# A transformer layer with routed experts: the end of attention reordered on three engines, two more fillers and longer ones at its end, and GpSimd drained between its transfers

## The chip, the cores and the metric

One core of a Trainium2 chip runs the whole program in one launch. The metric is the device time of one execution in microseconds. Before the change, three runs gave 194.4, 195.96 and 196.88, with a median of 195.96.

## The reference

Four images of 64x64 pixels become 256 tokens each, through three patch levels and a fusing product, and a class token stands ahead of them: 4 x 257 tokens of 192 numbers. One layer follows:

```python
h = h + attn(layernorm(h))      # 8 heads of 24, softmax over 257 keys, then w_proj and b_proj
h = h + ffn(layernorm(h))

route = softmax(x @ router_w + router_b)                 # 8 experts
max_prob, max_ind = route.max(-1), route.argmax(-1)
out = sum over e of where(max_ind == e, (silu(x @ w1[e]) * (x @ w2[e])) @ w3[e], 0)   # hidden size 512
out = out.astype(bfloat16) * max_prob
```

Each token goes through the one expert that its router picks. All is float32 except the cast of the experts' output.

## The kernel before, in words

Every engine has its own list of instructions, written out by hand in one block; semaphores alone order the engines among each other.

**Attention.** Heads are worked on in pairs (16 steps), groups of four heads share a tile (8 groups, two for each image). A step has TensorE's `attention(step)` (scores of one pair, and the turned scores of an earlier pair), VectorE's maxima of the scores, and ScalarE's `exps` of the turned ones. The key of the class token takes a chain of its own for each group n: VectorE `class_key_max` (L1428), GpSimd `class_key_over` (L592), ScalarE `class_key_exps` (L1157), then TensorE's `turn_maxes` ("nt", L820) and VectorE's `queries_over` (L1434), on which the turned scores of the group wait. A list, `PLAN`, says which other work each engine does in a step. `values(n)` multiplies the exponentials of a group with its values; `finish_group(n)` on VectorE (L1440 to L1443) divides by the sums and gives `ot_ready`.

**From attention to the experts.** For each image b: `first_residual` and `project` on TensorE put h plus the projection into PSUM; `second_residual` on VectorE (L1451 to L1459) takes mean and variance; `row_deviations` on GpSimd (L515) raises the variance to the power -0.5; `choose` on VectorE (L1469 to L1481) makes the logits and picks the expert; `route_exps` on ScalarE (L1170, L1175) takes the exponentials for the probability, and `keep_rows` (L1068) copies the rows out of PSUM; `rank` on TensorE counts the places of the tokens within their experts; `place_rows` and `keep_probs` on VectorE (L1489 to L1499) finish a row's target and its probability. Then `send_rows` on GpSimd scatters the rows, 128 in one indirect transfer (L564), to a table in HBM. The fourth image and the four class tokens (b = 3 and 4) make one last tile set. When the last of nine scatters has landed, SyncE starts to load the table back.

**Experts.** Ten slots of 128 rows follow: one for each expert, and two for the rows that did not fit there (how many such slots there are is read from the data). In each, VectorE normalises (L1592, L1593), TensorE turns (L980) and multiplies upwards (8 matmuls of 512 columns), ScalarE and VectorE make the gate and the product (L1229, L1599), TensorE turns again (L1032) and multiplies downwards, VectorE adds the row itself (L1608), and GpSimd scatters the result to the output, `slot_out` (L618). That scatter names an upper bound of the row numbers, so that empty rows are dropped. `all_out` waits until the last two have landed, and then the block ends: each engine runs a drain and all meet.

**Fillers.** `keep_warm(n, dst)` issues n float32 products of 512 columns whose result nobody reads; each appears as two matmuls in the trace. Five of them (10 matmuls) stand between `count` and the first slot.

Of the kernel before, what the change touches and what calls it, by code (L numbers as in the profile page):

```python
# [32 lines left out]
B = 4  # L33
# [4 lines left out]
S = N + 1  # L38
# [9 lines left out]
GROUPS = B * G  # L48
# [65 lines left out]
def build(nc, pix0, runs0, pix1, pix2, idx, idx_row, lwt, wft, bf, cls_tok, wqk, wv, wqt, wproj, wpt, rw, rb, wup, w3,  # L114
          consts, grids, interp2, out):
    with ExitStack() as ctx:
# [8 lines left out]
        def carve(at, *shape, of=area):  # L125

            n = 1
            for size in shape[1:]:
                n *= size
            names = " ".join("abcd"[:len(shape) - 1])  # L130
            sizes = dict(zip("abcd", shape[1:]))
            return of[0:shape[0], at:at + n].rearrange(f"p ({names}) -> p {names}", **sizes), at + n
# [7 lines left out]
        bank = [psum[:, i, :] for i in range(8)]  # L140
# [127 lines left out]
        y, at = carve(at, P, 2, C)  # L268
# [65 lines left out]
        END = STEPS - 2  # L334
# [29 lines left out]
        SPARE = {task: bank[RING[i % len(RING)]] for i, task in enumerate(in_ring)}  # L364
# [128 lines left out]
        def key_step(n):  # L493

            return max(n, 2 * n - 1)
# [11 lines left out]
        def _(pool):  # L507
# [43 lines left out]
            def token_scores(t, m):  # L551

                pool.tensor_scalar(h1_x[0:m, t, :], tok_x[0:m, t, 0:E], std1[0:m, t:t + 1], None, ALU.mult)\
                    .then_inc(h1x_ready, 1)

            pool.wait_ge(wvx_ev, 1)
            pool.wait_ge(rstd1_ready, 1 + B)
            then(pool.tensor_tensor(std1[:, 0:CLS], mv1[:, 0:CLS, 1], rstd1[:, 0:CLS], ALU.mult))
# [53 lines left out]
            send_rows(3)  # L612


            def slot_out(s):
                i = s % 2
                pool.wait_ge(y_ready, s + 1)
                pool.indirect_dma_start(out=out, out_offset=bass.IndirectOffsetOnAxis(ap=y_row[:, i:i + 1], axis=0),  # L618
                                        in_=y[:, i, :], in_offset=None, bounds_check=B * S - 1,
                                        oob_is_err=False).then_inc(y_out[i], 16)  # L620

            def all_out(s):
# [10 lines left out]
        def _(pe):  # L633
# [3 lines left out]
            def keep_warm(n, dst):  # L637

                for _ in range(n):
                    mm(dst, ident, k[:, 0:512], True, True)  # L640
# [224 lines left out]
            def values(n):  # L865

                b, g = divmod(n, G)
                pe.wait_ge(pt_ready, max(EXPED_AT[head] for head in range(HG * n, HG * (n + 1))) + 1)
                pe.wait_ge(v_ev, HALVES * (b + 1))
                pe.wait_ge(cp_ev, b + 1)  # L870
                free = n if VALUES[n - 1] is VALUES[n] else n - 1
                if free > 0:
                    pe.wait_ge(ot_ready, free)
                dst = VALUES[n]
                for j in range(HALVES):
                    for q in range(HG):
                        h = g * HG + q
                        mm(dst[q * HP:(q + 1) * HP, 0:S], v_sb[:, b, j, h, :], pt[:, h, j, :], j == 0, False)
                for q in range(HG):
                    last = mm(dst[q * HP:(q + 1) * HP, 0:S], vcls[:, g, q * HP:(q + 1) * HP], qa[:, n, :], False, True)  # L880
                last.then_inc(pv_mm, 1)

            def first_residual(b, dst):

                t, n, m = tiles(b)
                pe.wait_ge(h1x_ready, 1 + min(t + n, CLS))
                mm(dst[0:m, 0:n * CE], ident[0:m, 0:m], hx[0:m, t:t + n, :].rearrange("p i c -> p (i c)"), True, False)

            def project(b, dst):
                if b < B:  # L890
                    pe.wait_ge(ot_ready, G * (b + 1))
                n = HALVES if b < B else 1
                for i in range(n):
                    for g in range(G):
                        lhs, m = (ot[:, b, g, i * P:(i + 1) * P], P) if b < B else (ot[:, :, g, N], B)
                        last = mm(dst[0:m, i * CE:(i + 1) * CE], lhs, wproj_sb[:, g, :], False, (i, g) == (n - 1, G - 1))
                last.then_inc(proj_mm, 1)

            def rank(b, dst):

                t0, n = routed_tiles(b)
                out = dst[:, 0:n * E]
                mm(out, one_bf[0:1, :], base_bf[:, 0:n, :], True, False)
                for t in range(t0):
                    mm(out, one_bf[:, :], chosen[:, t, :].unsqueeze(1).broadcast_to([P, n, E]), False, False)
                pe.wait_ge(chosen_ready, b + 1)
                for t in range(t0, t0 + n):
                    m, at = (P, (t - t0) * E) if t < CLS else (B, (t - t0) * E)
                    last = mm(dst[:, at:at + E], tri_bf[0:m, :], chosen[0:m, t, :], False, t == t0 + n - 1)
                    for i in range(t - t0 + 1, n):  # L910
                        mm(dst[:, i * E:(i + 1) * E], one_bf[:, :], chosen[:, t, :], False, False)
                last.then_inc(rank_mm, 1)
# [46 lines left out]
            spare("ct", B - 1)  # L959
            values(GROUPS - 3)  # L960
            attention(STEPS - 1)
            first_residual(2, SPARE["pj", 2])
            values(GROUPS - 2)
            pe.wait_ge(rows_ready, 2)
            rank(1, SPARE["rk", 1])
            values(GROUPS - 1)
            project(2, SPARE["pj", 2])
            for b in (3, 4):
                first_residual(b, SPARE["pj", b])
            for b in (3, 4):  # L970
                project(b, SPARE["pj", b])
            rank(2, SPARE["rk", 2])
            rank(3, SPARE["rk", 3])
            count(0, SPARE["cn", 0])
            keep_warm(5, bank[4][:, :])

            def slot_turn(s):
                pe.wait_ge(xn3_ready, s + 1)
# [82 lines left out]
        def _(act):  # L1061
# [104 lines left out]
            def route_exps(b, _):  # L1166

                t, n = routed_tiles(b)
                act.wait_ge(top_ready, b + 1)
                act.activation(ntop[:, 0:n], top[:, 0:n, 0], ACT.Copy, scale=-1.0).then_inc(ntop_ready, 1)  # L1170
                act.wait_ge(ntop_ready, b + 1)
                if b:
                    act.wait_ge(prob_ready, b)
                for i in range(n):
                    act.activation(prob_e[:, i, :], logits[:, i, :], ACT.Exp, bias=ntop[:, i:i + 1],  # L1175
                                   accum_out=prob_s[:, i:i + 1]).then_inc(pexp_ready, 1)
# [10 lines left out]
            def tasks(plan):  # L1187
                for kind, n in plan:
                    if kind in work:
                        work[kind](n, SPARE[kind, n])  # L1190
# [9 lines left out]
            def all_exps(step):  # L1200
                for pair in exped[step]:
                    exps(2 * pair)
                    exps(2 * pair + 1)

            for step in range(END):
                all_exps(step)
                tasks(PLAN[step])
                for n in range(GROUPS):
                    if step == key_step(n):
                        class_key_exps(n)  # L1210


            all_exps(STEPS - 2)
            all_exps(STEPS - 1)
            route_exps(1, None)
            keep_rows(2)
            keep_rows(3)
            route_exps(2, None)
# [38 lines left out]
        def _(dve):  # L1257
# [178 lines left out]
            def finish_group(n):  # L1436

                b, g = divmod(n, G)
                dve.wait_ge(pv_mm, n + 1)
                then(dve.transpose(turn[:, :], VALUES[n][:, 0:N]))  # L1440
                then(dve.reciprocal(inv[:, :], turn[:, DEN:N:HP]))
                then(dve.transpose(factor[:, 0:N], inv[:, :].unsqueeze(2).broadcast_to([P, N // HP, HP])))  # L1442
                dve.tensor_tensor(ot[:, b, g, :], VALUES[n][:, 0:S], factor[:, :], ALU.mult).then_inc(ot_ready, 1)  # L1443
# [41 lines left out]
            def place_rows(b, src):  # L1485

                t, n = routed_tiles(b)
                dve.wait_ge(rank_mm, b + 1)
                dve.tensor_tensor(place[:, 0:n, :], src[:, 0:n * E].rearrange("p (i e) -> p i e", i=n),  # L1489
                                  chosen[:, t:t + n, :], ALU.mult).then_inc(place_ready, 1)  # L1490
                dve.wait_ge(place_ready, b + 1)
                with nc.allow_low_precision(reason="sums of one whole number below 2 ** 14 and zeros"):
                    dve.tensor_reduce(pos_i[:, t:t + n], place[:, 0:n, :], AX_X, ALU.add).then_inc(pos_ready, 1)

            def keep_probs(b):

                t, n = routed_tiles(b)
                dve.wait_ge(pexp_ready, PEXP[b])
                dve.reciprocal(rows[:, t:t + n, C + 2], prob_s[:, 0:n]).then_inc(prob_ready, 1)  # L1499
# [66 lines left out]
            class_turned(B - 1, SPARE["ct", B - 1])  # L1566
            finish_group(GROUPS - 3)
            place_rows(1, SPARE["rk", 1])
            finish_group(GROUPS - 2)
            keep_probs(1)  # L1570
            finish_group(GROUPS - 1)
            second_residual(2, SPARE["pj", 2])
            second_residual(3, SPARE["pj", 3])
            choose(2, None)
            second_residual(4, SPARE["pj", 4])
            place_rows(2, SPARE["rk", 2])
            keep_probs(2)
# [152 lines left out]
```

## Time and profile before

| | us |
|---|---|
| median of three runs (lowest, highest) | 195.96 (194.4, 196.88) |
| the profiled execution, its own time | 195.34 |
| its span, first to last instruction | 193.4 |
| TensorE busy in the span | 172.1 |
| VectorE, ScalarE, GpSimd busy | 101.5, 68.7, 52.9 |

The profiled execution lasted 1.9 us longer than the span it shows, and 0.62 us less than the median. "Busy" counts work that an engine executes and leaves out waits, register moves, branches and drains, which its sequencer runs. The start of the span to about 40 us is patches and tokens, then attention until about 117 us, the router until 131 us, and the experts until 188 us. The page's row of the granted TensorE clock shows 9 (nearly full speed) in 36 of 40 slices; those that begin at 116.0, 120.9, 130.5 and 188.6 us show 8, 5, 7 and 7.

### The profile page before, as it was taken

How to read it: one execution, taken by the hardware profiler on the slowest of the kernel's cores; microseconds unless marked ns; L12 is line 12 of the kernel's file. 1: busy time of each engine (PE TensorE's matmuls, PEld its weight loads, DVE VectorE, ACT ScalarE, POOL GpSimd, SP SyncE). 2: the span in 40 equal slices, each digit the busy share in tenths (PEclk: the TensorE clock that was granted, in tenths of full speed). 3: DMA queues.
4: the chain of work that ended last, by engine and by line, in shares of the span. 5: the costliest groups of instructions: out<-in, count | busy, mean ns of one | idle time of the engine just before them, and what ended most of it. 6: DMA issues, size and time to landing. Idle time of an engine off the chain costs nothing. (4 is left out here: it accounts for less than half of the span.)

```text
span 193.4 us, 3469 instructions
## 1 busy us (share of the span) xinstructions
PE 172.1 (89%) x1196; PEld 115.5 (60%) x1196; DVE 101.5 (52%) x337; ACT 68.7 (36%) x189; POOL 52.9 (27%) x80
## 2 busy tenths in 40 slices
PE   7999999989979999999998994768899999999830
PEld 3989896777748666667656562413366666655420
DVE  6889345493764666567777477711233333332300
ACT  2130123136456364344555513501233333333300
POOL 6877774141100110011041043620011111111240
PEclk9999999999999999999999998597999999999997
DMA  5971100499999999994010000112214995000000
GB/s 188 279 180 16 6 5 4 134 272 272 256 269 211 244 415 404 412 409 186 3 43 0 3 21 21 64 42 57 51 42 124 371 382 234 14 20 20 20 21 15
DMA packets 18095, 27.71 MB, mean 143 GB/s; under 512 B 2251, under 2 KB 14141, under 8 KB 18074
## 3 DMA queue, kind: packets, MB, share of 16 engines
q1 hardware_dynamic: 16258, 24.68, 42.2%
q0 software_dynamic: 1632, 2.07, 4.0%
q10 hardware_dynamic: 184, 0.69, 1.0%
q8 instruction: 12, 0.20, 0.5%
q14 instruction: 9, 0.07, 0.1%
HBM read 18.51 MB, written 9.11 MB: 143 GB/s over the span
## 5 line engine op out<-in xcount | busy, mean ns | idle before, releaser
L635 PE MATMUL psum<-wup_sb,area 64*128 64x512 f32 (+1 forms) x64 | 26.0, 657 | 0.6 <-ACT area L1068 0.6
L1414 DVE TENSOR_REDUCE nmax<-psum 128x2 f32<-128x512 f32 x32 | 20.4, 685 | 9.3 <-PE psum L635 9.3
L618 POOL DMA_INDIRECT out<-area,y_row x10 | 9.9, 992 | 51.1 <-DVE area L1608 51.1
L509 POOL DMA_INDIRECT area<-pix,idx_sb x22 | 21.4, 971 | 7.2 <-issue 6.0
L1151 ACT ACTIVATE area<-psum 128x512 f32<-128x512 f32 x32 | 17.1, 598 | 15.6 <-PE psum L635 15.6
L1068 ACT ACTIVATE area<-psum 128x256 f32<-128x256 f32 (+5 forms) x26 | 12.8, 494 | 20.4 <-PE psum L980 13.1
L635 PE MATMUL psum<-heads,wqk_sb 96*128 96x257 f32 (+1 forms) x80 | 19.5, 371 | 0.7 <-ACT heads L1068 0.5
L635 PE MATMUL psum<-heads 32*128 32x256 f32 x256 | 18.5, 399 | 0.9 <-DVE nmax L1414 0.7
L1599 DVE TENSOR_TENSOR area<-area,psum 128x512 f32<-128x512 f32 x10 | 6.9, 687 | 23.3 <-ACT area L1229 16.1
L635 PE MATMUL psum<-w_sb,wup_sb 128*128 128x192 f32 x80 | 17.2, 366 | 0.0
L635 PEld LDWEIGHTS psum<-heads,wqk_sb 96*128 96x128 f32 x80 | 12.9, 189 | 6.1 <-issue 4.0
L635 PEld LDWEIGHTS psum<-wup_sb,area 64*128 64x128 f32 (+1 forms) x64 | 8.3, 195 | 12.1 <-issue 11.2
L635 PEld LDWEIGHTS psum<-heads 32*128 32x128 f32 x256 | 11.9, 183 | 5.7 <-issue 5.3
L635 PEld LDWEIGHTS psum<-w_sb,wup_sb 128*128 128x128 f32 x80 | 14.8, 214 | 0.9 <-issue 0.9
L592 POOL TENSOR_TENSOR over<-nm_pad,tok_x 128x8 f32<-128x8 f32 x8 | 1.6, 205 | 40.8 <-DVE nm_pad L1428 40.8
L564 POOL DMA_INDIRECT routed_rows<-rows,pos_i x9 | 8.9, 991 | 12.7 <-DVE rows L1499 8.6
L1229 ACT ACTIVATE area<-psum 128x512 f32<-128x512 f32 x10 | 6.0, 597 | 16.8 <-PE psum L635 16.8
L635 PE MATMUL psum<-w_sb,area 128*128 128x192 f32 x64 | 11.7, 326 | 0.0
L635 PEld LDWEIGHTS psum<-w_sb,area 128*128 128x128 f32 x64 | 10.2, 190 | 0.0
L1293 DVE TENSOR_TENSOR w_sb<-psum,w_sb 128x384 f32<-128x384 f32 x10 | 5.5, 554 | 8.6 <-PE psum L635 8.6
L635 PE MATMUL psum<-heads,area 128*64 128x192 f32 (+2 forms) x64 | 9.0, 471 | 0.7 <-ACT area L1068 0.7
L635 PE MATMUL psum<-area,heads 128*32 128x257 f32 x128 | 9.0, 386 | 0.0
(182 smaller groups left out, 270.6 us busy)
## 6 DMA issues: line engine op xcount, KB each, us to landing
routed_rows<-empty SPq DMA_DIRECT2D x8, 882.0 KB, 13.2
wup_sb<-wup SPq DMA_DIRECT2D x8, 768.0 KB, 14.1
w_sb<-w SPq DMA_DIRECT2D x8, 384.0 KB, 16.0
heads<-wup SPq DMA_DIRECT2D x4, 768.0 KB, 5.1
heads<-w SPq DMA_DIRECT2D x4, 384.0 KB, 5.9
area<-routed_rows SPq DMA_DIRECT2D x8, 98.0 KB, 1.9
k<-consts ACTq DMA_DIRECT2D x1, 660.5 KB
wqk_sb<-wqk SPq DMA_DIRECT2D x1, 384.0 KB, 5.5
```

The costliest lines, as they stand in the source:

```text
L509: pool.indirect_dma_start(out=dst, out_offset=None, in_=src, in_offset=bass.IndirectOffsetOnAxis(ap=idx_sb[:, col:col + 1].bitcast(U32), a ...
L564: pool.indirect_dma_start(out=scratch, out_offset=bass.IndirectOffsetOnAxis(ap=pos_i[0:n, t:t + 1].bitcast(U32), axis=0), in_=rows[0:n, t, ...
L592: pool.tensor_tensor(over[:, r, :, :], nm_pad[:, r, :, DEN:P:HP], less, ALU.subtract).then_inc(over_ready, 1)
L618: pool.indirect_dma_start(out=out, out_offset=bass.IndirectOffsetOnAxis(ap=y_row[:, i:i + 1], axis=0), in_=y[:, i, :], in_offset=None, bou ...
L635: return pe.matmul(dst, lhs, rhs, start=first, stop=last)
L1068: return act.activation(dst, src, ACT.Copy)
L1151: act.activation(pt[:, h, :, 0:N], T_BANK[head][:, :].rearrange("p (j n) -> p j n", j=HALVES), ACT.Exp).then_inc(pt_ready, 1)
L1229: act.activation(gate[:, :], bank[0][:, :], ACT.Silu).then_inc(gate_ready, 1)
L1293: dve.tensor_tensor(picked, bank[PICK_BANK[j % len(PICK_BANK)]][:, 0:2 * RUN * B * V0] .rearrange("p (i c t) -> p i c t", i=2, t=RUN), pla ...
L1414: dve.tensor_reduce(nmax[:, head // HG % 2, :, head % HG], S_BANK[head][:, :].rearrange("p (i n) -> p i n", i=HALVES), AX_X, ALU.max, nega ...
L1599: dve.tensor_tensor(hid[:, :], gate[:, :], bank[1][:, :], ALU.mult).then_inc(hid_ready, 1)
```

## The change

On GpSimd: a drain after the token statistics, one after the last scatter to the table, and one ahead of every `slot_out` but the first; the bound of the row numbers is put in a register once, ahead of the slots.
On TensorE: `rank(1)` goes ahead of `values(6)`, and `first_residual(2)` behind it; one filler goes ahead of `rank(2)`, one ahead of `rank(3)`, and seven instead of five follow `count`.
On ScalarE: the exponentials of the last group's class key go ahead of the tasks of their step (`keep_rows(1)` among them), and `route_exps(1)` ahead of the exponentials of the last step.
On VectorE: `keep_probs(1)` goes ahead of `finish_group(6)`, and `choose(2)` ahead of `second_residual(3)`.

```diff
@@ -553,6 +553,7 @@
                 pool.tensor_scalar(h1_x[0:m, t, :], tok_x[0:m, t, 0:E], std1[0:m, t:t + 1], None, ALU.mult)\
                     .then_inc(h1x_ready, 1)
 
+            pool.drain()
             pool.wait_ge(wvx_ev, 1)
             pool.wait_ge(rstd1_ready, 1 + B)
             then(pool.tensor_tensor(std1[:, 0:CLS], mv1[:, 0:CLS, 1], rstd1[:, 0:CLS], ALU.mult))
@@ -612,11 +613,16 @@
             send_rows(3)
 
 
+            pool.drain()
+            last_row = pool.to_reg(B * S - 1)
+
             def slot_out(s):
                 i = s % 2
+                if s:
+                    pool.drain()
                 pool.wait_ge(y_ready, s + 1)
                 pool.indirect_dma_start(out=out, out_offset=bass.IndirectOffsetOnAxis(ap=y_row[:, i:i + 1], axis=0),
-                                        in_=y[:, i, :], in_offset=None, bounds_check=B * S - 1,
+                                        in_=y[:, i, :], in_offset=None, bounds_check=last_row,
                                         oob_is_err=False).then_inc(y_out[i], 16)
 
             def all_out(s):
@@ -959,20 +965,22 @@
             spare("ct", B - 1)
             values(GROUPS - 3)
             attention(STEPS - 1)
-            first_residual(2, SPARE["pj", 2])
-            values(GROUPS - 2)
             pe.wait_ge(rows_ready, 2)
             rank(1, SPARE["rk", 1])
+            values(GROUPS - 2)
+            first_residual(2, SPARE["pj", 2])
             values(GROUPS - 1)
             project(2, SPARE["pj", 2])
             for b in (3, 4):
                 first_residual(b, SPARE["pj", b])
             for b in (3, 4):
                 project(b, SPARE["pj", b])
+            keep_warm(1, bank[4][:, :])
             rank(2, SPARE["rk", 2])
+            keep_warm(1, bank[4][:, :])
             rank(3, SPARE["rk", 3])
             count(0, SPARE["cn", 0])
-            keep_warm(5, bank[4][:, :])
+            keep_warm(7, bank[4][:, :])
 
             def slot_turn(s):
                 pe.wait_ge(xn3_ready, s + 1)
@@ -1204,15 +1212,17 @@
 
             for step in range(END):
                 all_exps(step)
+                if step == END - 1:
+                    class_key_exps(GROUPS - 1)
                 tasks(PLAN[step])
-                for n in range(GROUPS):
+                for n in range(GROUPS - 1):
                     if step == key_step(n):
                         class_key_exps(n)
 
 
             all_exps(STEPS - 2)
+            route_exps(1, None)
             all_exps(STEPS - 1)
-            route_exps(1, None)
             keep_rows(2)
             keep_rows(3)
             route_exps(2, None)
@@ -1566,12 +1576,12 @@
             class_turned(B - 1, SPARE["ct", B - 1])
             finish_group(GROUPS - 3)
             place_rows(1, SPARE["rk", 1])
+            keep_probs(1)
             finish_group(GROUPS - 2)
-            keep_probs(1)
             finish_group(GROUPS - 1)
             second_residual(2, SPARE["pj", 2])
+            choose(2, None)
             second_residual(3, SPARE["pj", 3])
-            choose(2, None)
             second_residual(4, SPARE["pj", 4])
             place_rows(2, SPARE["rk", 2])
             keep_probs(2)
```

## Rows read from the trace of the kernel before

**Rows 1.** Both block ends: sequencer operations (q), count, ns min/median/max, starts.

```profile
L116 POOLq DRAIN  x1: 3428/3428/3428, 189.7 to 189.7; - x1
...
L1723 POOLq DRAIN  x1: 174/174/174, 0.3 to 0.3; - x1
```

**Rows 2.** The page's groups: busy us, mean ns | idle before.

```profile
L509 POOL DMA_INDIRECT area<-pix,idx_sb x22 | 21.4, 971 | 7.2 <-issue 6.0
...
L564 POOL DMA_INDIRECT routed_rows<-rows,pos_i x9 | 8.9, 991 | 12.7 <-DVE rows L1499 8.6
```

**Rows 3.** Line 618, the scatters to the output: register moves, and issue to landing.

```profile
L618 POOLq MOVE  x10: 29/29/38, 143.4 to 186.3; - x10
...
DMA to landing us min/median/max: 2.3/2.3/6.2
```

**Rows 4.** The chain that ended last, in order of time: start us, us, what.

```profile
126.15 1.94 DMA routed_rows<-rows,pos_i
...
131.74 4.71 PE psum L635 x8
...
187.10 0.98 POOL out L618
```

**Rows 5.** GpSimd's timeline: start us, us, engine, line, operation [idle before, releaser].

```profile
50.55 0.21 POOL L592 TENSOR_TENSOR over<-nm_pad,tok_x 128x8 f32<-128x8 f32 x1 [6.00 <-DVE nm_pad L1428]
...
102.73 0.20 POOL L592 TENSOR_TENSOR over<-nm_pad,tok_x 128x8 f32<-128x8 f32 x1 [2.89 <-DVE nm_pad L1428]
...
115.80 0.74 POOL L515 TENSOR_TENSOR rows<-vare,half_neg 128x2 f32<-128x2 f32 x1
119.36 0.86 POOL L515 TENSOR_TENSOR rows<-vare,half_neg 128x3 f32<-128x3 f32 x1 [2.82 <-DVE vare L1459]
...
144.24 1.04 POOL L618 DMA_INDIRECT out<-area,y_row  x1 [17.18 <-DVE area L1608]
...
184.20 0.98 POOL L618 DMA_INDIRECT out<-area,y_row  x1 [4.20 <-DVE area L1608]
```

**Rows 6.** TensorE's timeline around the router and the first two slots.

```profile
104.46 0.41 PE L820 MATMUL psum<-k,nm_pad 128*128 128x128 f32 x2 [0.62 <-ACT nm_pad L1157]
...
118.69 0.18 PE L635 MATMUL psum<-chosen,tri_bf 128*128 128x8 bf16 x1 [1.30 <-DVE chosen L1481]
...
121.92 0.19 PE L635 MATMUL psum<-chosen,tri_bf 128*128 128x8 bf16 x1 [2.62 <-DVE chosen L1481]
...
122.62 6.18 PE L635 MATMUL psum<-k 128*128 128x512 f32 x10
130.73 0.44 PE L980 MATMUL psum<-k,area 128*128 128x128 f32 x2 [1.93 <-DVE area L1593]
...
137.97 3.04 PE L635 MATMUL psum<-wup_sb,area 64*128 64x512 f32 x8
```

**Rows 7.** VectorE's timeline from the last groups to the last tile set.

```profile
110.71 0.17 DVE L1489 TENSOR_TENSOR place<-psum,chosen 128x16 f32<-128x16 f32 x1 [1.84 <-PE psum L635]
...
112.54 0.16 DVE L1499 RECIPROCAL rows<-prob_s 128x2 f32<-128x2 f32 x1
...
116.35 0.63 DVE L1451 BATCH_NORM_STATS2 stat<-psum 128x6 f32<-128x192 f32 x2 [1.11 <-PE psum L635]
...
117.38 0.36 DVE L1469 SCALAR_TENSOR_TENSOR logits<-h_x,rows,rb_sb 128x8 f32<-128x8 f32 x2
...
118.55 0.35 DVE L1451 BATCH_NORM_STATS2 stat<-psum 4x6 f32<-4x192 f32 x1
```

**Rows 8.** ScalarE's timeline at the last step of attention.

```profile
108.06 2.07 ACT L1151 ACTIVATE area<-psum 128x512 f32<-128x512 f32 x4 [1.80 <-PE psum L635]
```

**Rows 9.** Stretches: us; busy by engine, PE to POOL; granted clock; DMA.

```profile
119.10:122.50 3.40, 0.78 (x20) 0.64 (x18) 2.11 (x19) 1.54 (x9) 2.63 (x3) 0.50 0.09 32
122.50:125.90 3.40, 3.40 (x10) 1.59 (x6) 2.95 (x16) 1.34 (x2) 2.14 (x3) 0.50 0.17 59
...
132.80:136.10 3.30, 3.30 (x6) 1.39 (x5) 0.00 (x0) 0.60 (x1) 0.00 (x0) 0.50 0.26 61
```

## The prediction

> **What bounds the kernel now.** I read the chain of waits first. From 105 us on it is nearly all TensorE, with two interruptions: the router's end, where work passes from engine to engine up to the last scatter and its landing [rows 4], and the very end, where the last scatter to the output starts at 187.10 and nothing that counts as busy follows. So three places can give time: what TensorE waits for before the slots, the speed of the slots, and what comes after 187.10.
>
> Then the tail. The last scatter lands 2.3 us after its issue [rows 3], at 189.4. The span ends at 193.4. Looked up by line, the block's end shows why: GpSimd's closing drain takes 3.43 us, starting at 189.7 when all transfers have landed; its opening drain, with no transfer issued yet, takes 0.17 [rows 1]. Between the two, GpSimd issued 22 gathers, 9 and 10 scatters [rows 2, 3]: 41 transfers.
>
> Then TensorE's timeline [rows 6] and the granted clock [rows 9]. TensorE idles 0.62 us at 104.46, 1.30 and 2.62 around the choices of experts, and 1.93 before the first slot. After the router's gaps the clock is at its lower level (0.50, that is 1.2 of 2.4 GHz), from about 119.1 to 125.9, also under the first fillers. After the 1.93 gap it is there again at 132.8 to 136.1: the first slot's eight upward matmuls take 4.71 us [rows 4] against 3.04 in the second [rows 6]. That costs 1.67.
>
> **The change part by part.**
>
> *The closing drain.* If it costs by transfer, 41 cost 3.43 − 0.17 = 3.26, 0.08 each. After the change one is left: 0.17 + 0.08 = 0.25, a gain of **3.18**. Bounds: 0 (the cost is the end's own) and 3.26. I take the upper side, because the two drains of the same engine differ in nothing else that the trace shows. The Trainium skill (VectorE: DVE Perf Modes, "The DRAIN you can't avoid") holds that the drains of the preamble and postamble are a constant of about 12 ns on all five engines; by that this part would bring nothing. The 3.43 us row disagrees for GpSimd's last one.
>
> *The three drains put in.* The first, over 22 transfers, costs 0.17 + 22 × 0.08 = 1.9 and lies in GpSimd's idle 6.00 us ahead of 50.55 [rows 5]; of its small work there (the products that the class token needs) nobody is in a hurry. The second, 9 transfers, costs 0.9 plus the landing, in 17.18 idle us ahead of 144.24. Those between slots (0.25 each, behind a landing that comes 1.3 after the scatter's end) lie in about 4 us of idle time each [rows 5]. The last one doesn't quite fit: slot 8's scatter starts at 184.20 and lands at 186.5; if the drain waits for that, it ends at 186.6 to 186.8, while the last result was ready 0.8 before 187.10, at 186.3. Between nothing and 0.45 late: I take **−0.3**. If that cover were gone everywhere, see the first rival.
>
> *The register.* It takes away a MOVE of 0.03 us per slot [rows 3] that stands behind the wait; only the last is on the path. Bounds 0 and 0.06; taken as 0.
>
> *ScalarE's and TensorE's order at 104.* The transposes at 104.46 waited 0.62 us for ScalarE's class key exponential [rows 6], which stood behind `keep_rows(1)`. Ahead of it, it needs only GpSimd's difference of the keys, there at 102.93 [rows 5], and is done before TensorE's gap begins at 103.84, so TensorE goes on without one: 0.62 earlier for everything up to the router. `route_exps(1)` falls into ScalarE's idle 1.80 us ahead of 108.06 [rows 8] and costs nothing; without that cover it would delay the last exponentials and `values(7)`, by under a microsecond.
>
> *Rank, probabilities, scatters, deviations.* `rank(1)` ahead of `values(6)` and `keep_probs(1)` ahead of `finish_group(6)` let GpSimd send image 1's rows over 3 us sooner; before, it waited for VectorE at 112.54 [rows 7] and the two scatters held `row_deviations(2)` back to 115.80 [rows 5]. Now that starts when the variances are there. Image 2's were at 115.24 (116.35 − 1.11); they come 0.6 sooner with TensorE, and up to 1.1 where VectorE, which idled 1.84 for rank(1) at 110.71 [rows 7] and ran behind with its groups after that, no longer does. So the deviations start between 114.2 and 114.6 and end 0.74 later, at 115.0 to 115.4. `choose(2)` fills VectorE's 1.11 us of idle time ahead of 116.35 [rows 7] and lasts 1.17 (117.38 to 118.55): to 116.2 to 116.6. The two second residuals (116.35 to 117.38, and from 118.55 to the 119.28 or so at which GpSimd goes on) need 1.03 and 0.73: to 118.0 to 118.4. Against 119.3 that is 0.9 to 1.3 earlier, the 0.62 included. I take **1.2**; the lower end is 0.6. From 119.36 on [rows 5] the steps are the same and all shift: deviations, choice, rank, scatters, landing, loading. The next thing late is the choice of the last tile set, as before.
>
> *The fillers.* Ten matmuls took 6.18 us [rows 6], 3.3 of it at the lower clock [rows 9]; with twice the speed above, one is 0.87 and 0.44. A filler ahead of `rank(2)` or `rank(3)` (two matmuls, 0.87) lies in the gaps of 1.30 and 2.62, which it shortens; rank(2)'s result isn't needed until the second residuals are done. The fourteen last begin at 122.62 − 1.2 = 121.4; the first slot's rows are ready at 130.73 − 1.2 = 129.5. If the clock is low for the first 3.3 us, as before, they end at 121.4 + 3.3 + 10.2 × 0.44 = 129.2. A gap of 0.3 in place of 1.93, so the clock should stay up and the first slot runs as the second: **1.67**. At full speed throughout they end at 127.5 and leave 2.0, as much as before: gain 0. At the lower throughout they end at 133.6, 4.1 late. I take the first, whose clock the row before shows. The Trainium skill (TensorE: Matmul & The Clock Gate, its closing table) takes short pauses between bursts of matmuls as harmless to the clock; by that neither gap here should have cost anything and the longer fillers bring 0, the time being 192.0. The rows disagree: the clock did fall behind both.
>
> *The sum.* 3.18 − 0.3 + 1.2 + 1.67 = 5.75. The profiled execution would go from 195.34 to 189.6; it was 0.62 under the median of 195.96, from which I count: **190.2**.
>
> **The rivals.**
>
> *Drains that don't get cheaper (slower), 0.12.* A GpSimd drain costs 3.43 whenever a transfer went before, be it one or 41. For it: the two rows on drains fit it as well. Place: between slots. From landing (2.3) plus drain plus 0.8 to the next start, a slot's cycle passes TensorE's 5.0 (144.24 to 184.20 over eight [rows 5]) once a drain costs over 1.9. At 3.43 it is 6.5: nine of them from 141.4 put the last scatter at 200, and the time at 209. If the drain doesn't wait for landings the cycle is 5.2, the last scatter starts at 188.2, and the time is 197.1.
>
> *The closing drain is the end's own, 0.12.* The added drains are cheap and the last stays at 3.43: the change doesn't do there what it says. 190.2 + 3.2 = 193.4. Against: the opening drain of 0.17.
>
> *The first slot stays slow, 0.23.* The clock doesn't fall in the shortened router gaps (the fillers then end at 127.5), or falls behind another gap. 190.2 + 1.7 = 191.9.
>
> *The fillers run over, 0.07.* At the lower clock throughout: 190.2 + 4.1 = 194.3.
>
> *The forecast, 0.46.*
>
> **How the numbers follow.** The range takes in the forecast with its bounds (order 0.6 to 1.3, last drain 0 to −0.45, and the 1.6 by which the runs before lay under their median), and above it the slow first slot with the lower order gain and the drain of the end's own: 188.6 to 193.6. Left out are the slow drains and most of the overrun. A measurement tells about 2% from no change, 3.9 us, so 192.0 is the border. Faster: 0.43 of the forecast's 0.46 and half of the slow first slot, 0.55. Within 2%: the rest of these, the drain of the end's own, the overrun and a quarter of the first rival, 0.35. Slower: 0.10.
>
> **What would show it.** Drain: the closing one at about 0.25 us; those between slots short, ahead of the results they wait for, and the scatters 5.0 apart. Order: no gap at 104, GpSimd's last deviations at 118.1, the last scatter landing 1.2 earlier. Fillers: a gap under 0.5 before the first turn, a granted clock of 1.00 over the first slot and its eight matmuls at 3.0. It is wrong if a drain of one transfer takes over 1.9, if the closing drain stays, or if the first slot is still at 0.50.

## The result and the profile after

The changed kernel takes 190.82 us (median of five, 190.24 to 194.17) against 196.02 for the kernel before in the same comparison: a ratio of 0.9747, interval 0.9704 to 0.9791. The forecast was 190.2. That the sum came so close is in part luck: the last drain cost over a microsecond more than it has, and the gain that it credits to the fillers isn't shown to be theirs, as the runs below show. Ratios and their intervals go by the executions within 1.5% of the quickest of their kernel and medians by all, so that a ratio isn't the quotient of the medians beside it.

The profiled execution of the changed kernel happens to be its slowest, 194.17. It lies 3.35 us above the median, and its first slot, at the lower clock throughout, took 2.75 us more for its eight upward products than one at full speed. Its times up to the slots and after them can be read; its slot 0 is not typical.

First the drains, looked up by line (count, ns minimum/median/maximum, first and last start):

```profile
L116 POOLq DRAIN  x1: 127/127/127, 191.8 to 191.8; - x1
L556 POOLq DRAIN  x1: 2615/2615/2615, 43.4 to 43.4; - x1
L616 POOLq DRAIN  x1: 4052/4052/4052, 123.6 to 123.6; - x1
L622 POOLq DRAIN  x9: 2509/2773/6437, 143.7 to 184.7; - x9
```

The closing drain (L116) fell from 3.43 [rows 1] to 0.13 us. The others look long because a drain's row begins when the sequencer reaches it and includes the wait for what runs. L556 begins at 43.37, under the last deviation, which ends at 44.09; 1.9 us are its own, for 22 transfers. Those between slots last until the scatter ahead of them has landed, 2.5 to 2.8 as a rule and up to 6.4 while the late slots' weights are loaded (all 16 DMA engines are busy then: their share is 0.98 to 1.00 from 150 to 160 us).

Then GpSimd's timeline of the last scatters:

```profile
178.72 0.98 POOL L624 DMA_INDIRECT out<-area,y_row  x1 [4.04 <-DVE area L1618]
183.91 0.98 POOL L624 DMA_INDIRECT out<-area,y_row  x1 [4.20 <-DVE area L1618]
188.75 0.98 POOL L624 DMA_INDIRECT out<-area,y_row  x1 [3.86 <-DMA out<-area,y_row]
```

and, of the output's own view cut to the scatter that starts at 183.91, the time to its landing:

```profile
DMA to landing us min/median/max: 4.0/4.0/4.0
```

The last scatter doesn't wait for VectorE any more but for a DMA. The chain of waits gives the same stretch in order:

```profile
184.72 3.28 POOLq L622
188.00 0.53 issue
...
188.75 0.98 POOL out L624
```

VectorE's result was there at 186.5 (last product from 186.10, 0.41 long, in its timeline). The drain held the queue until 188.0, since slot 8's scatter took 4.0 us to land and not the 2.3 of most, and the last scatter, which the sequencer could only take up behind the drain, began 0.75 later: 2.22 behind its result, against 0.80 before.

Now the order. TensorE's timeline at the last step but one of attention, of the kernel before:

```profile
102.70 1.15 PE L635 MATMUL psum<-heads 32*128 32x256 f32 x16
```

and of the changed kernel, and GpSimd's timeline of it at the last deviations and the last scatter to the table:

```profile
103.28 1.15 PE L641 MATMUL psum<-heads 32*128 32x256 f32 x16
```

```profile
118.55 0.86 POOL L515 TENSOR_TENSOR rows<-vare,half_neg 128x3 f32<-128x3 f32 x1 [3.03 <-DVE vare L1469]
...
125.31 0.92 POOL L565 DMA_INDIRECT routed_rows<-rows,pos_i  x1 [0.31 <-issue]
```

The step itself starts 0.58 later in this execution, a difference that is there at 38 us already (GpSimd's first deviation of the token statistics, 38.53 after 37.96), before anything was changed. So distances from it are what compares: to the last deviations 15.27 after 16.66 before (119.36 − 102.70, [rows 5]), to the last scatter to the table 22.03 after 23.45 (126.15, [rows 4]). The new order saves **1.42**.

Last, TensorE before and in the first slot, and the clock by stretches (the column before the last two is the granted clock):

```profile
121.78 6.28 PE L641 MATMUL psum<-k 128*128 128x512 f32 x14
129.87 0.44 PE L988 MATMUL psum<-k,area 128*128 128x128 f32 x2 [1.81 <-DVE area L1603]
130.87 5.79 PE L641 MATMUL psum<-wup_sb,area 64*128 64x512 f32 x8 [0.56 <-ACT area L1076]
...
138.20 3.04 PE L641 MATMUL psum<-wup_sb,area 64*128 64x512 f32 x8
```

```profile
121.80:128.00 6.20, 6.20 (x15) 2.56 (x14) 3.08 (x17) 1.22 (x2) 3.06 (x4) 1.00 0.16 52
130.60:137.20 6.60, 6.22 (x10) 2.17 (x10) 1.03 (x3) 0.80 (x3) 0.00 (x0) 0.50 0.18 49
```

All fourteen fillers ran at the upper clock and ended early; 1.81 us of idle time followed, and the whole first slot ran at the lower level: 5.79 us where 3.04 is the full speed. That is 1.1 more than in the execution shown of before. The balance of the two profiled spans, 193.4 and 192.2: start +0.58, order −1.42, first slot +1.07, last scatter behind its result +1.42, its landing +0.4 (2.7 us where most take 2.3), closing drain −3.30; together −1.2.

### The profile page after: what moved, and what is told of

The parts are those of the page before. It is cut to its first block, busy times and chain, and to the rows that moved or that the text cites. A ratio compares the mean times of both kernels' runs of the same rounds, so it can differ in the third digit from the quotient of the medians.

```text
span 192.2 us, 3487 instructions
## 1 busy us (share of the span) xinstructions
PE 175.8 (91%) x1204; PEld 116.9 (61%) x1204; DVE 101.9 (53%) x337; ACT 68.6 (36%) x189; POOL 52.9 (28%) x80
## 4 chain that ended last, share of the span: by engine, by line
issue 28%; PE 17%; POOLq 8%; DVE 3%; POOL 2%
PE psum L641 17%; POOLq L622 7%; POOL routed_rows L565 1%; POOL rows L515 1%; POOLq L616 1%; POOL out L624 1%; PE psum L826 1%; DVE nmax L1424 0%; DVE stat L1461 0%; POOLq L402 0%; DVE topi L1489 0%; DVE logits L1479 0%; DVE turn L1450 0%; DVE factor L1452 0%; PE psum L816 0%
## 5 line engine op out<-in xcount | busy, mean ns | idle before, releaser
L641 PE MATMUL psum<-wup_sb,area 64*128 64x512 f32 (+1 forms) x64 | 27.1, 690 | 0.6 <-ACT area L1076 0.6
L641 PE MATMUL psum<-w_sb,wup_sb 128*128 128x192 f32 x80 | 17.7, 375 | 0.0
L641 PE MATMUL psum<-k 128*128 128x512 f32 x20 | 9.5, 607 | 0.0
```

The lines of the kernel that those rows point to most:

```text
L641: return pe.matmul(dst, lhs, rhs, start=first, stop=last)
```

## The experiments

Times of a group are told with the kernel before as it ran beside them on the same chip. The first group:

**No drain ahead of the last scatter.** 

> The changed kernel with drains only ahead of slots 1 to 8, none ahead of the last. Theory (the drain ahead of the last scatter waits until all 16 parts of slot 8's scatter have landed, at 187.93 in the changed kernel's trace, and the scatter starts 0.75 later, though its result was ready at 186.53): the last scatter starts 0.28 after its result, the closing drain then covers two landed transfers and takes 0.1 to 0.3, and the time falls by 1.5 to 2.0 against the changed kernel (190.8 to about 189.0; ratio to before 0.964). Rival (the straggling part lands at 187.93 anyway and holds up the scatter behind it): the scatter starts earlier but lands no earlier than before, and the time stays within 0.3 of 190.8.

```diff
-                if s:
+                if 0 < s <= E:
                     pool.drain()
```

Measured: 188.96 (188.31 to 192.27, 7 runs) against 195.86, ratio 0.9709 (0.9652 to 0.9765). GpSimd's timeline, and its closing drain by line:

```profile
182.92 0.98 POOL L624 DMA_INDIRECT out<-area,y_row  x1 [4.20 <-DVE area L1618]
185.81 0.98 POOL L624 DMA_INDIRECT out<-area,y_row  x1 [1.90 <-DVE area L1618]
```

```profile
L116 POOLq DRAIN  x1: 221/221/221, 188.4 to 188.4; - x1
```

The last scatter waits for VectorE again and starts 0.27 behind its result. In expected size and mechanism the theory holds: the start behind the result falls from 2.22 to 0.27, by 1.95, and the median is 1.9 under the changed kernel's. The two were timed on different chips, and the intervals of their ratios overlap; the same kernel timed again below (0.9655, 0.9627 to 0.9683) lies clear of the changed one's 0.9704 to 0.9791. The rival, that the late part of slot 8 would delay it anyway, falls: slot 8's scatter took 4.4 us to land here, and the last one landed at 188.1 all the same, 2.3 after its start.

**Two drains only.** 

> The changed kernel without any drain between slots: those after the statistics and after the last scatter to the table stay. Theory (a drain costs about 0.08 for each transfer since the drain before): the closing drain covers ten and takes 0.8 to 1.0, and the time is 0.8 above the kernel without the last drain only, about 189.8, so under the changed kernel's 190.8. Rival (any drain after at least a few transfers costs the full 3.4, and the short one of 0.13 was short because nothing but one landed transfer stood behind it): the closing drain takes 3.4 and the time is about 192.3.

```diff
-                if s:
-                    pool.drain()
```

Measured: 190.61 (189.39 to 191.75, 4 runs) against 195.86, ratio 0.9778 (0.9693 to 0.9862). The time by itself decides little (its interval reaches from under to over a gain of 2%); the drain's row does:

```profile
L116 POOLq DRAIN  x1: 876/876/876, 188.6 to 188.6; - x1
```

0.88 for ten landed transfers, as the theory had it, not 3.4.

**Order and fillers alone.** 

> The new order and the fillers alone: none of the added drains, and the bound of the row numbers as a number again. Theory: the closing drain takes 3.4 again, the last scatter starts 0.8 after its result as before; the time is before less 1.2 to 1.4 for the order, and less another 1.7 in executions whose first slot runs at the upper clock: 193.0 to 194.7, ratio 0.985 to 0.993. Rival (the fillers' clock is a matter of chance and has no lasting gain): 194.7 in all executions.

```diff
-            pool.drain()
-            last_row = pool.to_reg(B * S - 1)
+            last_row = B * S - 1
```

The lines shown are one place of three: the drain after the token statistics and those between the slots are taken out as well.

Measured: 194.63 (192.49 to 202.07, 10 runs), ratio 0.9957 (0.9895 to 1.0019). The runs of this group spread widely, before's too (193.05 to 202.19), and the median falls within the rival's figure as well as the theory's. The trace (193.77) says more: 22.02 from the last step but one to the last scatter to the table, so the order's 1.42 doesn't need the drains, and a closing drain of 3.43 again. It also shows what the prediction said of the fillers. They last until the first slot's rows are there, and the first slot runs at full speed:

```profile
121.35 7.97 PE L637 MATMUL psum<-k 128*128 128x512 f32 x14
129.42 0.44 PE L984 MATMUL psum<-k,area 128*128 128x128 f32 x2
130.43 3.04 PE L637 MATMUL psum<-wup_sb,area 64*128 64x512 f32 x8 [0.56 <-ACT area L1072]
```

The second slot's products start 32.15 after the last step but one of attention, against 35.27 before: 3.12 earlier, 1.42 of it the order and 1.66 the first slot. This execution gives 1.3 back at the end, where its last scatter, issued at 184.13, lands late (the output's view cut to it):

```profile
DMA to landing us min/median/max: 3.6/3.6/3.6
```

**Drains and register alone.** 

> The kernel before with the added drains and the register alone; order and fillers as before. Theory: the closing drain falls from 3.43 to 0.13 (3.3 less), the last scatter is 1.4 late behind slot 8's landing: 196.0 - 3.3 + 1.4 = 194.1, ratio 0.990. The gain of this kernel and that of the order alone add up to the changed kernel's 5.2. Rival (the drains in the slots cost the slots too): over 195.

 The edit is the change's GpSimd part on the kernel before. Measured: 193.79 (191.78 to 194.42, 10 runs) against 195.86, ratio 0.9941 (0.9895 to 0.9987). The medians are 2.1 apart, and by the ratio the gain is 1.2; the rows account for 1.7 (closing drain 3.43 to 0.13, last scatter 2.42 behind its result in place of 0.80). The rival, a cost within the slots, has no support: results come every 4.96 us there as before, although the scatters of slots 2 to 5 start 2.1 to 4.7 behind theirs. The y tile has two halves, so a late scatter has held up no result. Slot 8's scatter took 4.2 us to land here too.

The second group took the version without the last drain as its base, to see finer parts.

**No register.** 

> The kernel without the last drain, but with the bound of the row numbers given as a number again, so that a register move stands ahead of each scatter. Theory (the move takes the wait upon itself, and the scatter is handed to the engine only after it): each scatter starts 0.8 after its result instead of 0.28, and the time is 0.5 above that of the kernel without the last drain (189.0), at 189.5. Rival (the move costs its own 0.03): no difference, both under 0.1 apart in the start of the last scatter after its result.

```diff
-            last_row = pool.to_reg(B * S - 1)
+            last_row = B * S - 1
```

Measured: 189.58 (188.46 to 192.72, 6 runs), against 188.96 for the base on another chip, ratios 0.9686 and 0.9709: that alone can't tell 0.5 us. The traces can: the last scatter starts 0.83 behind its result (183.50 to 184.33) where the base has 0.27 (185.54 to 185.81), and 0.78 to 0.84 in every slot whose drain is over in time, against 0.27. The rows of line 624:

```profile
L624 POOLq MOVE  x10: 29/29/38, 140.7 to 183.5; - x10
```

The move is 29 ns long, and costs 0.5. Its last row begins at 183.5, when the result is there, so the wait sits on it; that the sequencer takes up the scatter only when it has gone is my reading of the 0.8 us that follow. The changed kernel has this gain in the six slots whose drain is over in time (0.27 to 0.29 behind the result), where it's worth nothing, and loses it in the last one, where the drain stands in the same place as the move.

**Five fillers.** 

> The kernel without the last drain, with the fillers of before: none around rank(2) and rank(3), five behind the count. Theory (the gap before the first slot lets the clock fall): a gap of about 2 before the first turn, the first slot's eight upward matmuls at 4.7 or more, and the time 1.5 to 2.0 above 189.0, at 190.5 to 191.0. Rival (the clock falls by chance and the fillers change nothing): within 0.4 of 189.0.

```diff
-            keep_warm(1, bank[4][:, :])
             rank(2, SPARE["rk", 2])
-            keep_warm(1, bank[4][:, :])
             rank(3, SPARE["rk", 3])
             count(0, SPARE["cn", 0])
-            keep_warm(7, bank[4][:, :])
+            keep_warm(5, bank[4][:, :])
```

Measured: 189.25 (188.06 to 192.3, 6 runs) against 195.51, ratio 0.9666 (0.961 to 0.9722). A miss: 1.5 to 2.0 more was expected, and the fastest three, at 188.1 to 188.3, are as fast as anything measured here. The profiled execution behaves as the theory says (gap 1.80, first slot at 4.58), but of its 192.3 about 2 us arose before the change had done anything: its last step but one of attention starts at 105.00, where most others have it at 102.6 to 103.5.

**Nine fillers.** 

> The kernel without the last drain, with nine fillers behind the count instead of seven. Theory (seven leave a gap of 1.8 and a slow first slot in executions whose clock stays up in the router, 192.3 and 191.2 of the seven runs; nine fill it): fewer or no slow executions, but where the clock is low under the first fillers they end 1.6 too late, so the fast executions lose up to 1.6; the median between 188.9 and 190.5, the highest under 191. Rival (the slow executions come from elsewhere): the slow ones remain as often and all lose.

 The edit is `keep_warm(9, ...)` in place of `keep_warm(7, ...)`. Measured: 189.63 (189.01 to 192.13, 6 runs), ratio 0.9703 (0.9662 to 0.9744). The median is 0.7 above that of the base on another chip, within what was expected, and the ratios are alike; one execution at 192.13 stays, over the expected 191. The expectation took 191.17, an execution of the base, for one with a slow first slot, and its trace says otherwise: no gap, the eight products at 3.04, and the last step but one at 105.10, 2.4 later than in the kernel before. The profile shows the eighteen last to run on past the first slot's rows:

```profile
121.07 9.69 PE L641 MATMUL psum<-k 128*128 128x512 f32 x18
131.54 3.04 PE L641 MATMUL psum<-wup_sb,area 64*128 64x512 f32 x8 [0.56 <-ACT area L1076]
```

From the last scatter to the table (124.60) to the first slot's products are 6.9 us, against 5.6 with seven fillers (124.72 to 130.31 in the kernel with one drain).

**One drain.** 

> The changed kernel with the first added drain alone, after the 22 gathers; 19 scatters are left for the closing one. If a drain costs by transfer (3.43 for 41, 0.88 for 10, 0.22 for 2, 0.13 for 1, all landed): 19 x 0.085 = 1.6. If it jumps to the full price somewhere: 3.4.

 The edit takes out of the changed kernel the drain behind the last scatter to the table and all those between slots. Measured: 189.97 (one run), and the row that it was for:

```profile
L116 POOLq DRAIN  x1: 1630/1630/1630, 186.1 to 186.1; - x1
```

1.63 for 19 transfers, on the theory's line.

**The old place of one choice.** 

> The kernel without the last drain, with VectorE's order of before at one place: second_residual(3) ahead of choose(2). Theory: choose(2) waits behind it, and GpSimd's last row_deviations starts 0.6 later, measured from the start of the last step but one of attention (15.27 after it in the changed kernel, 16.66 before): 15.9. Rival (TensorE's projection ends last either way): 15.3.

```diff
-            choose(2, None)
             second_residual(3, SPARE["pj", 3])
+            choose(2, None)
```

Measured in the trace: the last deviations start 15.96 after the step (102.79 to 118.75), against 15.27. That is 0.69 for this one swap. The rival's 15.3 falls.

```profile
118.75 0.86 POOL L515 TENSOR_TENSOR rows<-vare,half_neg 128x3 f32<-128x3 f32 x1 [3.71 <-DVE vare L1469]
```

One execution is enough for such a distance: in the ten traces with the whole new order it is 15.27 or 15.28 every time, and in the two with the old one 16.66 and 16.65.

**The old place of the class key's exponential.** 

> The kernel without the last drain, with ScalarE's last class key exponential behind keep_rows(1) again. Theory: TensorE idles 0.6 at the transposes of the last group, and GpSimd's last row_deviations starts 0.6 later, 15.9 after the start of the last step but one of attention. Rival (VectorE's chain of choices sets it, not TensorE): the gap returns and the start stays at 15.3 to 15.5.

```diff
-                if step == END - 1:
-                    class_key_exps(GROUPS - 1)
                 tasks(PLAN[step])
-                for n in range(GROUPS - 1):
+                for n in range(GROUPS):
```

Measured: 15.85 (103.04 to 118.89), 0.58 later, and the last step of attention starts 4.19 after the one before it, not 3.61. The swap's 0.6 goes through to the router. Together, if they add up, the two swaps make 1.27 of the 1.39 that the last deviations gained.

```profile
118.89 0.86 POOL L515 TENSOR_TENSOR rows<-vare,half_neg 128x3 f32<-128x3 f32 x1 [3.02 <-DVE vare L1467]
```

**Seven and five fillers side by side.** The one term without support was the fillers', so the pair ran again on one chip. 

> The kernel without the last drain once more, beside the next one on the same chip, since the two were timed on different ones and came 0.3 apart. Theory (the fillers save 1.67 in most executions): a median 1.0 to 1.7 under that of the kernel with five fillers. Rival (which executions have a low clock over the first slot depends mostly on how the clock's changes happen to fall, with five fillers as with nine): the medians within 0.5 of each other, both kernels with fast executions at 188.1 to 188.5 and slow ones above 190.

 

> The kernel without the last drain and with the fillers of before, beside the kernel with its own fillers on the same chip. Theory: 1.0 to 1.7 slower, more than half of its executions above 190. Rival: within 0.5, about half of the executions of either above 190.

 Measured: seven fillers 189.04 (188.2 to 191.53, 6 runs), ratio 0.9655 (0.9627 to 0.9683); five 188.51 (188.04 to 192.12, 6 runs), ratio 0.9631 (0.9606 to 0.9656). The theory falls. The lowest median measured belongs to the version without the last drain and with the five fillers of before, though its interval overlaps that of seven. Over both pairs, 3 of 13 executions with seven lie above 190 and 4 of 12 with five, and the median of all is 188.96 with seven and 188.5 with five. (Above 190 doesn't mean a slow first slot: the 191.17 among them had a quick one.) The traces show why the gap doesn't tell. Seven fillers, a gap of 1.75, and a first slot at full speed:

```profile
121.68 6.28 PE L641 MATMUL psum<-k 128*128 128x512 f32 x14
129.71 0.44 PE L988 MATMUL psum<-k,area 128*128 128x128 f32 x2 [1.75 <-DVE area L1603]
130.71 3.04 PE L641 MATMUL psum<-wup_sb,area 64*128 64x512 f32 x8 [0.57 <-ACT area L1076]
```

Five fillers: the clock falls in the router and stays low for most of them, so that they last 6.99 and the gap is 1.10:

```profile
120.77 0.19 PE L641 MATMUL psum<-chosen,tri_bf 128*128 128x8 bf16 x1 [3.39 <-DVE chosen L1489]
121.47 6.99 PE L641 MATMUL psum<-k 128*128 128x512 f32 x10
129.56 0.44 PE L986 MATMUL psum<-k,area 128*128 128x128 f32 x2 [1.10 <-DVE area L1601]
130.56 3.04 PE L641 MATMUL psum<-wup_sb,area 64*128 64x512 f32 x8 [0.56 <-ACT area L1074]
```

```profile
119.60:122.90 3.30, 2.13 (x17) 1.46 (x18) 2.52 (x19) 2.65 (x9) 2.22 (x3) 0.50 0.19 66
123.00:126.30 3.30, 3.30 (x5) 1.33 (x4) 1.74 (x10) 0.00 (x0) 2.29 (x3) 0.50 0.19 63
126.40:129.80 3.40, 2.30 (x7) 0.77 (x5) 0.60 (x2) 0.00 (x0) 0.00 (x0) 1.00 0.11 30
```

## Why the prediction was right or wrong

**The closing drain: right, in mechanism and size.** 3.18 was forecast and 3.30 came. Five closing drains of the runs lie on a line, transfers since the last drain and us: 1, 0.127; 2, 0.221; 10, 0.876; 19, 1.630; 41, 3.428. That is 0.083 each ((3.428 − 0.127) / 40). The one in the token stage took 1.9 for 22, as forecast, under cover. The Trainium skill (VectorE: DVE Perf Modes, "The DRAIN you can't avoid") has the drains of preamble and postamble at a constant of about 12 ns. Those of this kernel's own block end took 0.05 to 0.19 us on the four other engines and 0.13 to 3.43 on GpSimd, so no such constant holds for them, and the measurement decides. The rivals of a fixed price and of a cost of the end's own both fall.

**The drains between slots: right on the cover, wrong on the last.** Eight of nine cost nothing, even at up to 6.4 us. The step that failed is the −0.3 ahead of the last scatter: it measured −1.42. Two things were missing from its bounds. I took the landing from the line's 2.3 [rows 3], but slot 8's scatter needed 4.0, and not by accident: in all thirteen traces taken after the prediction it took 3.5 to 4.5 us (the trace of before has no landing for it); and I let the next scatter start right after the drain or when it would have anyway, though the sequencer takes 0.75 from the drain's end to the scatter's start. The version without this drain regains 1.95 in its rows (2.22 to 0.27 behind the result), and 1.9 in the medians (188.96 against 190.82; the two ran on different chips, with before at 195.86 and 196.02).

**The register: wrong.** Taken as 0 with an upper bound of 0.06, from the move's own length. It is worth 0.56 where the wait's end is followed at once by the scatter (0.83 against 0.27), by the place of the wait and not by the length of the move. In the changed kernel the last drain eats it, so that the sum didn't show the error.

**The order: right, mis-sized.** 1.2 was forecast, within 0.6 to 1.3, and 1.42 came, just over the upper end. The two swaps that were worked out step by step show in their own runs: 0.58 and 0.69. What was missed is small: the last deviations gained 1.39 and the last scatter a further 0.03.

**The fillers: right about the first slot, wrong about its cause.** The term of 1.67 was read off one execution: a gap of 1.93, a slow slot, hence fill the gap. The first slot at full speed did come: the eight products took 3.04 us in ten of the twelve profiled executions with the new order (two of these with one swap undone), and 4.70 and 4.69 in the two with the old one. Six of the nine with seven fillers even went as the sum has it, with a lower clock under a part of the fillers, 7.97 us for them and no gap. But the changed kernel's own profiled execution shows the sign that the prediction named for being wrong, a first slot at 0.50, and the longer fillers aren't shown to make the difference: five, beside seven on the same chip, are no slower.

The step that failed is the one from the length of the gap to the clock of the slot behind it. Gaps of 1.93, 2.06, 1.81 and 1.80 us came before slow first slots and gaps of 1.79, 1.75 and 1.10 before fast ones, with either number of fillers. The Trainium skill (TensorE: Matmul & The Clock Gate, its closing table) takes such short pauses as harmless: the first four disagree. My own rule is contradicted by the last three, above all by 1.79 and 1.75. (If the fillers bring nothing, the prediction's own figures give 191.9, not 192.0.)

The measured 5.2 is larger than what the other rows name: 3.30 + 1.42 − 1.42 leaves 1.9, about the size of a first slot at full speed. Against the kernel before, the versions with the new order and the drains but the last keep a remainder of 1.7 and 1.6 with seven fillers and of 1.1 and 2.1 with five (6.9, 6.7, 6.3 and 7.3 measured, less 3.21 for the closing drain, 0.53 for the register and 1.42 for the order), while drains on the old order keep 0.4. That the remainder is the first slot is borne out by the pair's profiled executions: 189.14 with seven and 188.77 with five, each within 0.3 of its median, and both with 3.04.

What makes the first slot quick more often isn't shown. The likeliest reading is the new order itself, with one idle stretch in the router instead of two. The mean granted clocks of all executions fit: 0.968 to 0.991 in the two runs with the new order and five fillers, and 0.954 to 0.976 for the kernel before beside them. But they are means over whole executions, and order and fillers alone gained 1.2 in the median, no more than the order's rows, with a late last landing of 3.6 us in the one execution that was profiled.

**The total.** 5.75 was forecast against 5.2: about 1.1 too little taken for the last drain, 0.2 too little given to the order and 0.1 to the closing drain, and 1.67 credited to fillers for which no run shows a gain in time, where 1.9 came, about a first slot at full speed, from a cause that stays open. Had it not come, the measured time would have been 192.7 against the forecast of 190.2; there the number owes its closeness to luck.

## What to carry to other kernels

If GpSimd has issued many indirect transfers, put a drain in each long idle time of its queue, at 0.08 us a transfer, so that the closing one has nothing left to do; but never directly ahead of the scatter that ends the chain, since a drain also waits for the last landing (it ended at 188.00, when slot 8's scatter had taken 4.0 us from 183.91). Read the landing of the very scatter in question and not the median of its line. Put operands that need a register in it ahead of time, so that the wait sits on the transfer itself. Before crediting fillers with a clock level seen in one profile, time the kernel without them on the same chip.

## What was unexpected of the hardware

A register move of 29 ns between a wait and an indirect transfer delays the transfer by 0.5 us. Slot 8's scatter to the output took 3.5 to 4.5 us to land in every trace that shows it, where the three ahead of it took 2.3; why stays open. And the same idle gap of 1.8 us ahead of the same matmuls was followed by 3.04, 4.58 or 5.79 us for the same eight products, as the granted clock over them was up, low for a part, or low throughout.
